# Flamingo layer with gated cross-attention and routed experts: the block loop's second transposes and down products one block later, and twelve buffers

## The chip, the cores and the metric

The kernel runs on one core of one Trainium2 chip. The metric is the device time of one execution in microseconds (us). The kernel before was timed three times: 184.24 us in the median, 183.98 to 185.16.

## The reference

Eight sequences of 128 tokens, width 128. Cross-attention with 16 heads of 64 and an additive mask comes first, then a layer of experts: one shared, and the best two of eight for each token.

```python
x = x + tanh(g_xattn) * xattn(layernorm(x), ctx, ctx, mask, Wq, Wk, Wv, Wo)   # 16 heads
y = layernorm(x)
shared = (silu(y @ sg.T) * (y @ su.T)) @ sd.T                 # width 256 inside
probs = sigmoid(y @ router.T + bias)
scores, idx = top_k(probs, 2);  scores /= scores.sum(-1)
routed = sum over the two experts e of a token:
         score_e * ((silu(y @ gate_e) * (y @ up_e)) @ down_e)
x = x + tanh(g_ffn) * (shared + routed)
```

## The kernel before

All five engines run programs written out by hand; they meet through semaphores alone, and each engine works in the order of its program. Attention runs in four pairs of sequences. While it runs, GpSimd scatters each finished token's normalised row twice, once for each chosen expert, with an indirect DMA into a table in DRAM (`xs`), where each expert's rows lie together. A row carries 128 values, the place of its result and its weight (WIDTH is 132).

Then comes the block loop, on which the change falls. BLOCKS is 23: as many groups of 128 rows as the eight experts can need in the worst case. Which rows and which expert a block has is read from a small table in SBUF; blocks that the table does not need gather rows without tokens, and are worked like the others. The first five (EARLY) are full blocks that are known before the last tokens are routed. One block n goes through these stages:

- SyncE gathers 128 rows into a buffer `xg` (`gather`, L290 to L293), as one DMA at an address read from the table.
- TensorE transposes them (`block_transpose`, L638), ScalarE copies the high part (`block_hi`, L852), VectorE makes the low part (`block_lo`, L1244).
- TensorE makes gate and up in three passes of 512 columns (`block_gate_up`, with L328 to L330). Two PSUM banks (`s_bank`) alternate.
- ScalarE applies silu (`block_silu`, L858), VectorE multiplies (`block_hidden`, L1251).
- TensorE transposes the product in two halves (`block_hidden_transpose`, L654), into the one bank `hT_bank`; VectorE copies it out (`block_hidT`, L1257).
- TensorE makes the down product (`block_down`, L663, four matmul instructions), into the one bank `y_bank`; ScalarE scales it with the row's weight into `y_sb` (`block_y`, L864).
- GpSimd scatters the result rows to `ys` in DRAM (L1449), an indirect DMA whose places come with the gathered rows; a row without a token is left out. Its semaphore is `y_out`.

The loop in program order on TensorE is L673 to L686: in step n the transpose of block n+2, gate-up of n+1, the down product of n-1, the second transposes of n. The expert's weights are addressed by a register, loaded in L591. ScalarE's step (L869 to L880) is high part n+2, silu n+1, result n-1; VectorE's (L1268 to L1283) is copy of n-1, low part n+2, product n+1. Work of the shared expert stands between: one unit before the loop, one in step 3, two after the loop (L687 to L695), each with silu (L831) and product (L1203).

The buffers `xg` and `y_sb` and the semaphores `in_xg` and `y_out` go in a ring of IN_FLIGHT = 8: the gather of block n waits until the scatter of block n-8 has landed (L292). After its gathers SyncE reads eight quotas from SBUF (L309, made by `quota_steps` on VectorE): how often each of the eight `y_out` must have been raised until the last block with tokens has landed. Then it waits for them (L314) and reads the results back in four DMAs (L223). VectorE adds the shared expert (L1209) and the rows (L1290) into `x_sb`, GpSimd sums the two rows of a token for the last two quarters (L1455), and four DMAs store the output (L228).

Of the kernel before, what the change touches and what calls it, by code (L numbers as in the profile page):

```python
# [35 lines left out]
LAST = len(ROUTED) - 1  # L36
SEEN = 6
EARLY = (SEEN * P * TOP_K - E_ROUTED * (P - 1)) // P + 1
PAD_ROWS = SLOTS // P // 5
IN_FLIGHT = 8  # L40
FEWEST = TOKENS * TOP_K // P // IN_FLIGHT
EPS = 1e-5
HUGE = 3.0e38
# [12 lines left out]
def build(nc, x, ctxT, mask, wqT, wkT, wvT, woT, gu, down, routerT, rows, ident, before, out):  # L56
    with ExitStack() as stack:
        def sb(name, shape, dt=F32):
            return stack.enter_context(nc.sbuf_tensor(name, shape, dt))
# [66 lines left out]
        hotsum = sb("hotsum", [P, E_ROUTED], BF16)  # L126
        at = sb("at", [P, 2, TOP_K, E_ROUTED])
        slot = sb("slot", [P, B, TOP_K], U32)
        more, quotas = sb("more", [P, IN_FLIGHT]), sb("quotas", [P, IN_FLIGHT], I32)
        total, share = sb("total", [P, B]), sb("share", [P, B])  # L130
        exists, upto, below = sb("exists", [P, CANDIDATES]), sb("upto", [P, CANDIDATES]), sb("below", [P, CANDIDATES])
# [1 line left out]
        full, early = sb("full", [P, CANDIDATES]), sb("early", [P, CANDIDATES])  # L133
        table_f, table = ([sb(f"{n}{i}", [P, 2], t) for i in range(2)] for n, t in (("table_f", F32), ("table", I32)))

        xg = [sb(f"xg{i}", [P, WIDTH]) for i in range(IN_FLIGHT)]
        xg_hi, xg_lo = ([sb(f"xg_{n}{i}", [P, P], F32R) for i in range(2)] for n in ("hi", "lo"))
        sil, hid = ([kT_flat[:, a + i * I_FFN:a + (i + 1) * I_FFN] for i in range(2)] for a in (1024, 1536))
        hidT = [v_sb[0][:, i * I_FFN:(i + 1) * I_FFN].rearrange("p (c t) -> p c t", c=2) for i in range(2)]
# [93 lines left out]
        @block.sync  # L233
        def _(sp):
            def load_w(name, src, half):
                cols = slice(half * 512, (half + 1) * 512)
                sp.dma_start(w_raw[name][:, cols], src[:, cols]).then_inc(in_w[name][half], 16)

            sp.dma_start(x_sb[:, 0:2, :], x[:, 0:2, :]).then_inc(in_x0, 16)
            load_w("k", wkT, 0)  # L240
            sp.dma_start(ctx_sb[:, 0:2 * P], ctxT[:, 0:2 * P]).then_inc(in_ctx0, 16)
            load_w("q", wqT, 0)
            load_w("k", wkT, 1)
            load_w("q", wqT, 1)
            sp.dma_start(x_sb[:, 2:B, :], x[:, 2:B, :]).then_inc(in_x, 16)
            sp.dma_start(mask_sb[0][:], mask[0]).then_inc(in_mask[0], 16)
            load_w("v", wvT, 0)
            load_w("v", wvT, 1)
            sp.dma_start(ctx_sb[:, 2 * P:], ctxT[:, 2 * P:]).then_inc(in_ctx, 16)
            sp.dma_start(mask_sb[1][:], mask[1]).then_inc(in_mask[1], 16)  # L250
            sp.dma_start(wo_sb[:], woT).then_inc(in_wo, 16)
            sp.dma_start(router_sb[:], routerT).then_inc(in_router, 16)
            sp.dma_start(before_sb[:], before).then_inc(in_before, 16)
            sp.dma_start(rows_sb[:], rows.partition_broadcast(P)).then_inc(in_rows, 16)

            def load_expert(e):
                if 2 <= e < EXPERTS - 1:
                    sp.wait_ge(wlo_ready["kqv"[(e - 2) // 2]][(e - 2) % 2], 1)
                if e == EXPERTS - 1:
                    sp.wait_ge(gulo_ready, 1)  # L260
                sp.dma_start(staged[e], gu[e]).then_inc(in_gu[e], 16)

            for e in range(EXPERTS - 1):
                load_expert(e)
            sp.dma_start(down_sb[:], down).then_inc(in_down, 16)

            def clear(part):
                rows = slice(part * PAD_ROWS, (part + 1) * PAD_ROWS)
                sp.dma_start(xs.rearrange("(p r) c -> p r c", p=P)[:, rows, :], pad[:]).then_inc(in_pad, 16)

            sp.wait_ge(pad_ready, 2)
            clear(0)
            clear(1)
            load_expert(EXPERTS - 1)
            for p in range(1, PAIRS):
                for i in range(2):

                    sp.wait_ge(ttr_done, HEADS * (2 * p + i - 1))
                    sp.dma_start(mask_sb[i][:], mask[2 * p + i]).then_inc(in_mask[i], 16)
                    if p == 1:  # L280
                        clear(2 + i)
                if p == 1:
                    clear(4)

            def find(n):
                late = n >= EARLY
                row = n - EARLY * late
                return sp.value_load(table[late][row:row + 1, 0:1]).with_bounds(min_val=0, max_val=CANDIDATES)

            def gather(n, c):  # L290
                if n >= IN_FLIGHT:
                    sp.wait_ge(y_out[n % IN_FLIGHT], 16 * (n // IN_FLIGHT))  # L292
                sp.dma_start(xg[n % IN_FLIGHT][:], xs[bass.ds(c * P, P), :]).then_inc(in_xg[n % IN_FLIGHT], 16)  # L293

            sp.wait_ge(table_ready, 1)
            found = [find(n) for n in range(EARLY)]
            sp.wait_ge(scattered[0], 16 * SEEN * TOP_K)
            for n in range(EARLY):
                gather(n, found[n])
            sp.wait_ge(table_ready, 2)  # L300
            found += [find(n) for n in range(EARLY, IN_FLIGHT)]
            sp.wait_ge(scattered[1], 16 * (B - SEEN) * TOP_K)
            for n in range(EARLY, IN_FLIGHT):
                gather(n, found[n])
            for n in range(IN_FLIGHT, BLOCKS):
                gather(n, find(n))

            def quota(i):
                return sp.value_load(quotas[0:1, i:i + 1], min_val=16 * FEWEST, max_val=16 * (FEWEST + 1))  # L309

            sp.wait_ge(quota_ready, 2)
            due = [quota(i) for i in range(IN_FLIGHT)]
            for i in range(IN_FLIGHT):
                sp.wait_ge(y_out[i], due[i])  # L314
            for n in range(4):
                load_y(sp, n)
            store_out(sp, 0)
            store_out(sp, 2)
            for i in range(IN_FLIGHT):
                sp.wait_ge(y_out[i], 16 * len(range(i, BLOCKS, IN_FLIGHT)))  # L320
            sp.wait_ge(out_sem, 64)
# [3 lines left out]
        def _(pe):  # L325
# [347 lines left out]
            for n in range(BLOCKS):  # L673
                if n + 2 == EARLY:
                    pe.wait_ge(h_done, 1)
                    shared_pass(1, 0)
                    shared_pass(1, 1)
                if n + 2 < BLOCKS:
                    block_transpose(n + 2)
                if n + 1 < BLOCKS:  # L680
                    block_gate_up(n + 1, experts[n + 1])
                if n + 2 < BLOCKS:
                    experts[n + 2] = block_expert(n + 2)
                if n:
                    block_down(n - 1, experts.pop(n - 1))
                block_hidden_transpose(n)  # L686
            pe.wait_ge(xglo_ready, BLOCKS)  # L687
            shared_pass(2, 0)
            block_down(BLOCKS - 1, experts[BLOCKS - 1])
            shared_pass(2, 1)  # L690
            pe.wait_ge(hid_ready, BLOCKS)
            shared_pass(3, 0)
            shared_pass(3, 1)
            down_step(0)
# [4 lines left out]
        def _(act):  # L699
# [127 lines left out]
            def silu(unit):  # L827
                act.wait_ge(gu_done, unit + 1)
                if unit >= 2:
                    act.wait_ge(h_done, unit - 1)  # L830
                act.activation(silu_sb[:, unit % 2, :], shared_banks[unit][0][:], ACT.Silu).then_inc(silu_done, 1)  # L831
# [37 lines left out]
            for n in range(BLOCKS):  # L869
                if n + 2 < BLOCKS:  # L870
                    block_hi(n + 2)
                if n + 1 < BLOCKS:
                    block_silu(n + 1)
                if n:
                    block_y(n - 1)
                if n == 0:
                    silu(0)
                if n + 2 == EARLY:
                    silu(1)
            block_y(BLOCKS - 1)  # L880
            for unit in range(2, 4):
                silu(unit)
# [5 lines left out]
        def _(dve):  # L888
# [208 lines left out]
            def quota_steps():  # L1097

                beyond = float(IN_FLIGHT * FEWEST - EARLY) + 0.5
                dve.tensor_scalar(more[:], iota_sb, beyond, upto[:, CANDIDATES - 1:], ALU.add, ALU.is_le).then_inc(quota_ready, 1)  # L1100
                dve.wait_ge(quota_ready, 1)
                dve.tensor_scalar(quotas[:], more[:], 16.0, 16.0 * FEWEST, ALU.mult, ALU.add).then_inc(quota_ready, 1)

            def run(steps, count):
# [161 lines left out]
            run(last_table, 3)  # L1266
            block_hidden(0)
            for n in range(BLOCKS):  # L1268
                if n:
                    block_hidT(n - 1)  # L1270
                run(last_table, 1)
                if n + 2 < BLOCKS:
                    block_lo(n + 2)
                if n == 1:
                    hidden(0)
                run(last_table, 1)
                if n + 1 < BLOCKS:
                    block_hidden(n + 1)
                run(last_table, 1)
                if n + 1 == EARLY:  # L1280
                    hidden(1)
                if n == 2 * EARLY:
                    quota_steps()  # L1283
# [211 lines left out]
```

## Time and profile before

| | |
|---|---|
| profiled execution, its own time | 184.24 us |
| its span, first to last instruction | 182.4 us |
| TensorE (PE) busy, matmuls | 164.9 us, 90% |
| weight loads (PEld) | 139.3 us, 76% |
| VectorE (DVE) | 128.2 us, 70% |
| ScalarE (ACT) | 108.7 us, 60% |
| GpSimd (POOL) | 110.0 us, 60% |
| granted TensorE clock, mean | 0.996 |
| DMA | 17.34 MB, 95 GB/s on average |

Busy time is the time in which an engine has an instruction running. Matmuls overlap in the pipeline, and their ends are modelled, so a TensorE that reads as 90% busy can still be waiting inside; the idle time of the weight loads (PEld) is then the better sign. SPq is SyncE's own queue, on which issues of DMAs show. In a row, `out<-in` names the tiles without their buffer numbers: `v` and `kT` are reused in the block loop for the transposed product and for silu and product, `pt` for `hT_bank` and `y_bank`, `probsT` for `y_sb`, `s_even` and `s_odd` for the two gate-up banks.

### The profile page before, as it was taken

What the parts mean: (1) busy time and instruction counts of PE and PEld (TensorE: products, weight loads), DVE (VectorE), ACT (ScalarE), POOL (GpSimd) and SP (SyncE); (2) the same over time, 40 slices, a digit from 0 to 9 for tenths busy, and PEclk for the clock granted to TensorE, in tenths of its full rate; (3) what the DMA queues carried; (4) which work ended last, traced back from release to release, by engine and by line L of the source; (5) the groups of instructions that cost most, each with busy time, mean ns of one, the idle gap of its engine ahead of it and who ended that gap; (6) DMA issues with size and microseconds to landing.
All of it is one profiled execution on the core that took longest, in us unless ns stands there. A gap on an engine that the chain in (4) does not pass through costs nothing.

```text
span 182.4 us, 4677 instructions
## 1 busy us (share of the span) xinstructions
PE 164.9 (90%) x1412; PEld 139.3 (76%) x1412; DVE 128.2 (70%) x613; ACT 108.7 (60%) x403; POOL 110.0 (60%) x139
## 2 busy tenths in 40 slices
PE   7899889999999999999999998988899988798880
PEld 7787669987889996889996878766587866576770
DVE  2789978657897768787769787777946666456273
ACT  4557997478579277579277587515545545455310
POOL 3675799846695824965625956585445654465622
PEclk9999999999999999999999999999999999999998
DMA  5999993900000000001000000013122222221173
GB/s 152 280 356 394 412 403 141 398 2 4 16 0 18 0 5 0 31 18 44 0 4 0 20 15 31 15 48 95 38 79 67 71 59 64 59 55 38 32 222 115
DMA packets 11096, 17.34 MB, mean 95 GB/s; under 512 B 2076, under 2 KB 6946, under 8 KB 10945
## 3 DMA queue, kind: packets, MB, share of 16 engines
q1 hardware_dynamic: 9504, 14.59, 23.7%
q0 software_dynamic: 1280, 2.20, 3.7%
q8 instruction: 12, 0.20, 0.5%
q10 hardware_dynamic: 288, 0.26, 0.4%
q14 instruction: 12, 0.09, 0.1%
HBM read 9.99 MB, written 7.51 MB: 96 GB/s over the span
## 4 chain that ended last, share of the span: by engine, by line
PE 60%; DVE 14%; ACT 8%; POOL 6%; issue 5%; DMA 3%; another core or an unknown queue 1%; SPq 1%; DVEq 0%; POOLq 0%
PE misc L408 7%; PE pt L663 6%; PE s_even L371 6%; PE o_bank L397 6%; ACT probs L727 5%; PE pt L654 4%; PE proj_q L328 3%; PE pt L382 3%; PE proj_k L328 3%; DMA wq_raw<-wqT 3%; DVE probs L939 3%; PE proj_k L330 2%; PE proj_k L329 2%; PE proj_q L330 2%; PE proj_q L329 2%
## 5 line engine op out<-in xcount | busy, mean ns | idle before, releaser
L727 ACT ACTIVATE probs<-probs,negmax 128x128 f32<-128x128 f32 x128 | 50.0, 395 | 8.5 <-DVE negmax L939 8.5
L1340 POOL TENSOR_TENSOR probs<-probs,rinv 128x512 f32<-128x512 f32 x32 | 33.1, 1045 | 25.7 <-DVE rinv L953 25.5
L1449 POOL DMA_INDIRECT ys<-probsT,xg x23 | 22.5, 979 | 20.9 <-ACT probsT L864 11.8
L727 ACT ACTIVATION_READ_ACCUMULATOR probs<-probs,negmax 128x1 f32 x128 | 24.4, 191 | 0.0
L1370 POOL DMA_INDIRECT xs<-xrow,slot x16 | 16.3, 1019 | 7.4 <-issue 4.8
L939 DVE CUSTOM_DVE_ANT_0 probs<-s_even,mask 128x128 f32<-128x128 f32 x64 | 18.1, 283 | 3.6 <-issue 3.6
L663 PEld LDWEIGHTS pt<-down_sb,v 128*128 128x128 f32 x92 | 12.1, 190 | 11.2 <-issue 11.1
L382 PE MATMUL pt<-ident_sb,probs 128*128 128x128 f32 x128 | 17.6, 277 | 2.3 <-POOL probs L1340 1.1
L663 PE MATMUL pt<-down_sb,v 128*128 x92 | 15.7, 294 | 4.4 <-DVE v L1257 3.8
L371 PE MATMUL s_odd<-kT,qT 64*128 64x128 f32 x128 | 18.5, 285 | 0.0
L371 PE MATMUL s_even<-kT,qT 64*128 64x128 f32 x128 | 18.5, 284 | 0.0
L939 DVE CUSTOM_DVE_ANT_0 probs<-s_odd,mask 128x128 f32<-128x128 f32 x64 | 18.1, 284 | 0.0
L382 PEld LDWEIGHTS pt<-ident_sb,probs 128*128 128x128 f32 x128 | 14.0, 141 | 4.4 <-issue 2.7
L716 ACT COPY qT<-proj_q 128x512 f32<-128x512 f32 x12 | 7.1, 588 | 16.8 <-PE proj_q L330 16.8
L371 PEld LDWEIGHTS s_even<-kT,qT 64*128 64x128 f32 x128 | 15.4, 187 | 2.1 <-issue 1.4
L397 PE MATMUL o_bank<-probsT,v 128*64 128x128 f32 x240 | 16.4, 279 | 0.0
L371 PEld LDWEIGHTS s_odd<-kT,qT 64*128 64x128 f32 x128 | 15.4, 187 | 0.0
L397 PEld LDWEIGHTS o_bank<-probsT,v 128*64 128x64 f32 x240 | 12.8, 136 | 3.4 <-issue 2.5
L408 PE MATMUL misc<-wo_sb,oT 128*128 128x128 f32 x112 | 14.3, 280 | 1.0 <-DVE oT L961 1.0
L408 PEld LDWEIGHTS misc<-wo_sb,oT 128*128 128x128 f32 x112 | 13.0, 192 | 2.0 <-DVE oT L961 1.7
L864 ACT ACTIVATE probsT<-pt,xg 128x128 f32<-128x128 f32 x23 | 8.4, 367 | 9.8 <-PE pt L663 6.8
L1257 DVE COPY v<-pt 128x256 f32<-128x256 f32 x23 | 9.7, 422 | 4.4 <-PE pt L654 3.6
(287 smaller groups left out, 454.4 us busy)
## 6 DMA issues: line engine op xcount, KB each, us to landing
xs<-pad SPq DMA_DIRECT2D x5, 858.0 KB, 5.6
xg<-xs SPq DMA_DIRECT2D x23, 66.0 KB
down_sb<-down SPq DMA_DIRECT2D x1, 1152.0 KB, 8.8
probs<-ys SPq DMA_DIRECT2D x4, 256.0 KB, 4.2
gu_raw<-gu SPq DMA_DIRECT2D x3, 256.0 KB, 5.8
wk_raw<-wkT SPq DMA_DIRECT2D x2, 256.0 KB, 3.9
wq_raw<-wqT SPq DMA_DIRECT2D x2, 256.0 KB, 5.2
mask<-mask SPq DMA_DIRECT2D x8, 64.0 KB, 2.0
```

Source lines behind the costliest of these rows:

```text
L328: pe.matmul(dst, a_hi, b_hi, start=True, stop=False)
L371: mm = pe.matmul(s_bank[odd][:, j * P:(j + 1) * P], qT[rows, 4 * half + j, i * P:(i + 1) * P], kT[rows, 4 * half + j, i * P:(i + 1) * P], ...
L382: mm = pe.transpose(pt_bank[u][:, j * P:(j + 1) * P], probs[:, r, 4 * u + j, :], ident_sb[:])
L397: mm = pe.matmul(o_of.get(g, o_bank)[DK * odd:DK * (odd + 1), j * P:(j + 1) * P], v_sb[i][:, h * DK:(h + 1) * DK], probsT[:, half, 2 * j + ...
L408: mm = pe.matmul(misc[:, 0:P], oT[:, c // 4, c % 4, :], wo_sb[:, c, :], start=(c == 0), stop=(c == CHUNKS - 1))
L663: mm = pe.matmul(y_bank[:, 0:P], hidT[n % 2][:, c, :], down_sb[:, bass.ds(e * I_FFN + c * P, P)], start=(c == 0), stop=(c == 1))
L727: e = act.activation(probs[:, r, l, :], probs[:, r, l, :], ACT.Exp, bias=negmax[:, r, l:l + 1], scale=-1.0, accum_out=rowsum[:, r, l:l + 1])
L939: dve.tensor_tensor_reduce(probs[:, r, l, :], s_bank[l % 2][:, (l // 2) * P:(l // 2 + 1) * P], mask_sb[r // 2][:], -1.0, HUGE, ALU.add, AL ...
L1257: dve.tensor_copy(hidT[n % 2][:].rearrange("p c t -> p (c t)"), hT_bank[:, 0:I_FFN]).then_inc(hidT_ready, 1)
L1340: pool.tensor_tensor(quad, quad, rinv[:, r, 4 * u:4 * u + 4].unsqueeze(2).to_broadcast([P, 4, P]), ALU.mult).then_inc(norm_done, 1)
L1370: pool.indirect_dma_start(out=xs, out_offset=bass.IndirectOffsetOnAxis(ap=slot[:, b, k:k + 1], axis=0), in_=xrow[:, b, k, :], in_offset=No ...
L1449: pool.indirect_dma_start(out=ys, out_offset=bass.IndirectOffsetOnAxis(ap=xg[n % IN_FLIGHT][:, P:P + 1].bitcast(U32), axis=0), in_=y_sb[n ...
```

## The change

On TensorE, the steps from 4 on take the second transposes of block n-1 and the down product of n-2, behind gate-up; the steps up to 3 (FIRST) stay as they were, but for the second transposes of block 3, which move to step 4. The results of blocks follow on ScalarE one step later, and VectorE's copy moves behind the low part, ahead of the product. After the loop the last transposes and two down products are laid between the shared passes. The ring is 12 long: gathers and results have twelve buffers, the gathers in the tiles `xn` and `ctx_sb` of the attention stage, which the loop does not need otherwise. The first eight gathers (AHEAD) are issued as before; those of blocks 8 to 11 then follow without a wait for a scatter. Quotas are twelve, and are compared in units of rows against `edges` instead of `iota_sb`, with one VectorE operation more.

```diff
+FIRST = EARLY - 2
+AHEAD = EARLY + 3
-IN_FLIGHT = 8
+IN_FLIGHT = 12
...
-        xg = [sb(f"xg{i}", [P, WIDTH]) for i in range(IN_FLIGHT)]
+        homes = [xn.rearrange("p b d -> p (b d)"), ctx_sb]
+        each = IN_FLIGHT // 2
+        xg = [homes[i // each][:, (i % each) * WIDTH:(i % each + 1) * WIDTH] for i in range(IN_FLIGHT)]
...
-            found += [find(n) for n in range(EARLY, IN_FLIGHT)]
+            found += [find(n) for n in range(EARLY, AHEAD)]
...
-            for n in range(IN_FLIGHT, BLOCKS):
+            for n in range(AHEAD, BLOCKS):
                 gather(n, find(n))
...
-                if n:
+                if n > FIRST:
+                    block_hidden_transpose(n - 1)
+                if 1 <= n <= FIRST:
                     block_down(n - 1, experts.pop(n - 1))
-                block_hidden_transpose(n)
+                if n < FIRST:
+                    block_hidden_transpose(n)
+                if n > FIRST + 1:
+                    block_down(n - 2, experts.pop(n - 2))
             pe.wait_ge(xglo_ready, BLOCKS)
             shared_pass(2, 0)
-            block_down(BLOCKS - 1, experts[BLOCKS - 1])
+            block_hidden_transpose(BLOCKS - 1)
+            block_down(BLOCKS - 2, experts.pop(BLOCKS - 2))
             shared_pass(2, 1)
-            pe.wait_ge(hid_ready, BLOCKS)
+            block_down(BLOCKS - 1, experts.pop(BLOCKS - 1))
             shared_pass(3, 0)
...
-                if n:
+                if 1 <= n <= FIRST:
                     block_y(n - 1)
+                if n > FIRST + 1:
+                    block_y(n - 2)
...
+            block_y(BLOCKS - 2)
             block_y(BLOCKS - 1)
...
-                dve.tensor_scalar(more[:], iota_sb, beyond, upto[:, CANDIDATES - 1:], ALU.add, ALU.is_le).then_inc(quota_ready, 1)
+                dve.tensor_scalar(limit[:], upto[:, CANDIDATES - 1:], float(P), None, ALU.mult).then_inc(quota_ready, 1)
                 dve.wait_ge(quota_ready, 1)
+                dve.tensor_scalar(more[:], edges[:, 0:IN_FLIGHT], beyond * P, limit[:], ALU.add, ALU.is_le).then_inc(quota_ready, 1)
+                dve.wait_ge(quota_ready, 2)
...
-                if n:
+                if 1 <= n <= FIRST:
                     block_hidT(n - 1)
                 run(last_table, 1)
...
                 run(last_table, 1)
+                if n > FIRST:
+                    block_hidT(n - 1)
                 if n + 1 < BLOCKS:
                     block_hidden(n + 1)
```

## Rows read from the trace of the kernel before

**Rows 1.** The page's fourth part: the chain that ended last, shares of the span.

```profile
PE 60%; DVE 14%; ACT 8%; POOL 6%; issue 5%; DMA 3%; another core or an unknown queue 1%; SPq 1%; DVEq 0%; POOLq 0%
```

**Rows 2.** Waits, 128 to 172 us: engine, line, what ended them; total us, times, longest.

```profile
PEld pt L663 <- issue: 11.1, 22, 1.7
...
PE pt L663 <- DVE v L1257: 3.8, 6, 1.3
```

**Rows 3.** Timeline of step 8: start, length, engine, line, operation [idle before <- releaser].

```profile
142.86 0.27 PE L638 MATMUL o_bank<-ident_sb,xg 128*128 128x128 f32 x1
...
143.07 0.42 DVE L1257 COPY v<-pt 128x256 f32<-128x256 f32 x1
...
143.62 0.52 PEld L663 LDWEIGHTS pt<-down_sb,v 128*128 128x128 f32 x4 [0.22 <-issue]
143.68 0.66 PE L663 MATMUL pt<-down_sb,v 128*128 x4
...
144.06 0.25 PEld L654 LDWEIGHTS pt<-ident_sb,kT 128*128 128x128 f32 x2
144.18 0.38 PE L654 MATMUL pt<-ident_sb,kT 128*128 128x128 f32 x2
...
144.38 0.37 ACT L864 ACTIVATE probsT<-pt,xg 128x128 f32<-128x128 f32 x1
144.39 0.27 PE L638 MATMUL misc<-ident_sb,xg 128*128 128x128 f32 x1
```

**Rows 4.** Timeline, 154 to 157 us, around a stall.

```profile
154.37 0.40 PE L330 MATMUL s_odd<-gu_lo,xg_hi 128*128 x1
...
154.91 0.98 POOL L1449 DMA_INDIRECT ys<-probsT,xg  x1 [0.55 <-issue]
...
155.44 0.27 PE L638 MATMUL misc<-ident_sb,xg 128*128 128x128 f32 x1
...
156.37 0.38 ACT L858 ACTIVATE kT<-s_odd 128x256 f32<-128x256 f32 x1 [1.96 <-remote]
```

**Rows 5.** Timeline of GpSimd: two scatters that follow each other closely.

```profile
152.02 0.98 POOL L1449 DMA_INDIRECT ys<-probsT,xg  x1 [1.59 <-ACT probsT L864]
153.38 0.98 POOL L1449 DMA_INDIRECT ys<-probsT,xg  x1 [0.38 <-issue]
```

**Rows 6.** Timeline of TensorE: a wait in step 5, then step 6, 21 and later.

```profile
139.01 0.71 PE L663 MATMUL pt<-down_sb,v 128*128 x4 [0.34 <-DVE v L1257]
...
139.78 0.27 PE L638 MATMUL o_bank<-ident_sb,xg 128*128 128x128 f32 x1
...
166.85 0.48 PE L328 MATMUL s_even<-gu_hi,xg_hi 128*128 x1
...
167.73 0.71 PE L663 MATMUL pt<-down_sb,v 128*128 x4
...
169.26 0.71 PE L663 MATMUL pt<-down_sb,v 128*128 x4 [0.60 <-issue]
...
173.41 1.95 PE L582 MATMUL proj_k<-down_sb,qT 128*128 128x128 f32 x16
```

**Rows 7.** Waits of SyncE's queue, 120 to 183 us.

```profile
SPq L293 <- DMA ys<-probsT,xg: 7.3, 7, 2.4
...
SPq L314 <- DMA ys<-probsT,xg: 4.6, 1, 4.6
```

**Rows 8.** Timeline, 162 to 180 us: the last gather, the last results, their read-back and sums.

```profile
162.41 0.33 SPq L293 DMA_DIRECT2D xg<-xs  x1
...
169.61 0.98 POOL L1449 DMA_INDIRECT ys<-probsT,xg  x1 [0.58 <-issue]
...
172.41 1.38 SPq L223 DMA_DIRECT2D probs<-ys  x4
...
177.23 1.62 POOL L1455 TENSOR_TENSOR probs<-probs 128x256 f32<-128x256 f32 x2 [3.58 <-DMA probs<-ys]
...
178.96 0.76 DVE L1290 TENSOR_TENSOR x_sb<-probs,x_sb 128x256 f32<-128x256 f32 x2
```

More of the change, by code:

```diff
@@ L128, in build @@
         slot = sb("slot", [P, B, TOP_K], U32)
+        limit = sb("limit", [P, 1])
         more, quotas = sb("more", [P, IN_FLIGHT]), sb("quotas", [P, IN_FLIGHT], I32)
@@ L300, in _ @@
             sp.wait_ge(table_ready, 2)
-            found += [find(n) for n in range(EARLY, IN_FLIGHT)]
+            found += [find(n) for n in range(EARLY, AHEAD)]
             sp.wait_ge(scattered[1], 16 * (B - SEEN) * TOP_K)
-            for n in range(EARLY, IN_FLIGHT):
+            for n in range(EARLY, AHEAD):
                 gather(n, found[n])
-            for n in range(IN_FLIGHT, BLOCKS):
+            for n in range(AHEAD, BLOCKS):
                 gather(n, find(n))
@@ L309, in quota @@
                 return sp.value_load(quotas[0:1, i:i + 1], min_val=16 * FEWEST, max_val=16 * (FEWEST + 1))
-            sp.wait_ge(quota_ready, 2)
+            sp.wait_ge(quota_ready, 3)
             due = [quota(i) for i in range(IN_FLIGHT)]
```

## The prediction

> **What bounds the kernel now.** I read the chain that ended last first: TensorE holds 60% of it [rows 1], and its last third is the loop over 23 blocks of routed tokens. The question is then what TensorE waits for in that loop. The waits between 128 and 172 us name one place, the down products of line 663: their weight loads stand idle 11.1 us in 22 of 23 blocks, and the part of it that could be traced was ended by VectorE's copy of the transposed hidden rows (3.8 us in six waits) [rows 2]. One step without a disturbance shows how. The copy runs from 143.07 to 143.49, the down product's first load starts at 143.62, after 0.22 us in which no weights were loaded: the loads idled for the copy. The transposes that the copy needs stand at the end of the step before, so transposes, copy, down product, transposes form a ring, and this ring is the step: 1.53 us from one gather transpose (142.86) to the next (144.39) [rows 3].
>
> The second thing to see is what breaks that pace. From step 6 (139.78) to the last gate-up (166.85) the loop needs 27.07 us for 15 steps, 4.1 us more than 15 × 1.53 [rows 6]. One of four stalls stands in [rows 4]: TensorE's gate-up product ends at 154.77 by its row, ScalarE's silu starts at 156.37, 1.6 us late, and a scatter of GpSimd lies over the gap (154.91 to 155.89) and ends 0.48 us before it is over. All four look so (each cost about 1 us); 19 other scatters do no harm. TensorE's own next instructions start on time meanwhile (155.44). I read it as TensorE's signals arriving late, not as TensorE standing still.
>
> **The change, part by part.** Letters: T gather transpose, G gate-up, H second transposes, D down product. Before, a step is T(n+2), G(n+1), D(n-1), H(n). After, from step 4 on, it is T(n+2), G(n+1), H(n-1), D(n-2).
>
> *Pace.* The copy between H(n-1) and D(n-1) now has T, G and H of the next step as cover. Costs by [rows 3]: T and G 0.82 (142.86 to 143.68), D 0.44 (its loads, 143.62 to 144.06), H 0.21 (144.18 to 144.39), together 1.47 without the wait. Bounds for the new step: 1.36, the closest two scatters have followed each other [rows 5], and 1.53, no gain. I take 1.49, nearest to the sum, as the loads run ahead of the matmuls and the whole 0.22 was never lost. Gain: 15 × 0.04 = 0.6 us (0 to 2.5).
>
> *Stalls.* Today a late signal hits a ring without slack. Afterwards the tightest distance is the single bank of the down products: its scaling by ScalarE ended at 144.75, 1.07 after D began at 143.68 [rows 3], and the next D begins a step of 1.49 later, a slack of 0.42. A stall of 1 us then costs 0.6. Saved: 4 × 0.42 = 1.7 us (0 to 4.1).
>
> The row gives TensorE's end as 154.77, and TensorE starts on time after it. The Trainium skill, page Perfetto Trace Analysis, section Tensor Engine Instruction, says that this end is estimated from the instruction's size, while the start is observed and the signal follows an acknowledgement of the writes. By the row the array ran on and slack absorbs 1.7 us; by the rule it may itself have been held, and nothing is absorbed (the third rival).
>
> *Into the new order.* In steps 3 to 5 one H (0.21), one D (0.44) and the 0.34 us that D(4) waits for its copy [rows 6] drop out ahead of T(8): 1.0 us earlier. H and D are paid back in the tail.
>
> *Tail on TensorE.* Before, from G(22) at 166.85 to the shared down product at 173.41: 6.56 us, with a wait of 0.60 in it [rows 6]. After: G 0.71 (0.82 less T's 0.11), four D 1.76, three H 0.63, four shared passes of the same shape as G 2.84, and some 0.4 of waiting in step 22, where H(21) and D(20) follow their copies closely (0 to 0.7): 6.34. Gain 0.2.
>
> *Tail of the result rows.* The read-back of the rows waits for the last block that holds tokens. That is block 20: there is one scatter a block, and the third from last, block 20's, starts at 169.61; the read starts at 172.41, 2.8 us after it, and the scatters of blocks 21 and 22 come one step and two steps later, too late for that read to have waited for them [rows 8]. D(20) stands 0.88 after G(22) now (167.73) [rows 6]; after, behind H, D, H and 0.4 of waiting, 1.97. So this path **loses 1.1 us** against the loop. It is as tight as TensorE's: GpSimd's sums wait for the read-back (3.58 us idle), run 177.23 to 178.85, and the last add on VectorE, half of the 0.76 row, starts at about 179.3 [rows 8]. That leaves 0.4 of slack; I use 0.3 (0 to 0.5).
>
> *Twelve buffers.* A gather waits for the scatter of block n-12 instead of n-8: four steps sooner, less the step by which results are late. SyncE's seven waits for scatters (7.3 us) [rows 7] mostly go. Gain 0, since the waits that [rows 2] come from show no TensorE wait ended by a gather. Without the buffers the later results would push gathers by a step. The homes of the buffers move no instruction. SyncE loads 12 quotas instead of 8: from its last gather (162.41) to the read at 172.41 it has 10.0 us, 4.6 of them idle in its one long wait there [rows 7, 8], so eight cost at most 5.4 and four more 2.7, inside the 4.6. VectorE's one extra quota operation works on one number a partition and is bounded by the copy's 0.42 [rows 3]; it falls in step 10, behind that step's copy and beside gate-up. Cost 0 (0.4 at worst). ScalarE takes the results of block n-2 behind the same silu; its last silus wait for the last result, but their consumer on TensorE has the first shared down product (1.95 us) [rows 6] as cover.
>
> **Sum.** TensorE's path: 1.0 + 0.6 + 1.7 + 0.2 = 3.5 earlier. Path of the rows: 1.0 + 0.6 + 1.7 - 1.1 + 0.3 = 2.5 earlier, and this one now ends last. The profiled execution took 184.24 us (span 182.4 and 1.84 around it), which is also the median of the three runs: 184.24 - 2.5 = **181.7 us**.
>
> **Rivals.** (1) Forecast, 0.45; its own range 180.6 to 182.9. (2) Stalls vanish: with another order TensorE's signals fall between the scatters, or the slack takes them whole: 2.4 more, 179.3. For it, 19 of 23 scatters are harmless now; against it, the scatters stay 23, in the same place after D. 0.17. (3) TensorE is held itself and no stall is absorbed: 181.7 + 1.7 = 183.4. Against it speak the starts of [rows 4]; for it, that all of its signals come late. 0.19. (4) The change does not do what it says: D's 0.22 is TensorE's own preparation of an address, not the copy, so neither pace nor slack is won: 1.0 - 1.1 + 0.3 = 0.2, 184.0. For it: the idle loads carry "issue" as their end [rows 2]; against it, the load follows the copy by 0.13. 0.08. (5) Slower: the address of (4) costs in a second place. G too addresses its weights by a register and now follows D and one T without H's cover. If 0.25 opened ahead of each G, the step would be 1.74: 15 × 0.25 = 3.75, 185.4; with the stalls unabsorbed, 187.1. It decides from 1.66 a step on (2.5 / 15 more than 1.49). Against it: G's first load follows T's at once today, though H is only 0.21 of cover. 0.11, most of it beyond 1%.
>
> **How the numbers follow.** The range holds (1), (3), (4) and nearly all of (2): 179.3 from the stalls, 184.1 from no pace and no absorption. Left out are (5) and little else. 1% (1.84 us) is about what a measurement here can tell from no change; faster by more means under 182.4: most of (1) and (2), 0.6. Within 1%: (3), (4), the edges of (1) and (5), 0.31. Slower: 0.09.
>
> **What would show it.** Right: the down loads' idle time of 11.1 us mostly gone; undisturbed steps near 1.49; scatters still 23 with a few gaps on ScalarE of 1 us or more, whose cost in the pace of T is smaller; GpSimd's sums waiting longer for the read-back than for TensorE; the read-back 2.2 to 2.8 us earlier than 172.41. Wrong: idle loads moved to line 328; steps of 1.53; gaps that TensorE's starts follow one to one. I would be wrong mostly by the stalls: 4.1 us of them hang on a cause that I infer from four places.

## The result and the profile after

The changed kernel is **slower by half a per cent**: 185.02 us in the median (183.62 to 186.05, 42 runs) against 183.92 us (182.88 to 185.56, 42 runs), a ratio of 1.0052 with a 95% interval of 1.0034 to 1.0070. The forecast was 181.7 us. The profiled execution took 184.58 us, with a span of 182.8 us (182.4 before).

The idle loads, the first thing that the prediction went for, are mostly gone, as it said. In the waits of the changed kernel from 128 to 172 us (engine, line, what ended them; total us, times, longest) the down products (L668 now) have 4.2 us in 7 blocks where [rows 2] had 11.1 in 22:

```profile
POOL ys L1467 <- ACT probsT L875: 15.0, 8, 2.6
ACT probsT L875 <- PE pt L668: 11.7, 17, 1.4
...
PEld pt L668 <- issue: 4.2, 7, 0.9
PEld pt L659 <- issue: 4.0, 4, 1.4
...
DVE v L1273 <- remote: 3.3, 2, 1.6
...
PE pt L668 <- ACT probsT L875: 2.0, 4, 0.7
```

The stalls are not gone. This is GpSimd's timeline in the changed kernel (start, length, engine, line, operation [idle before <- releaser]), the scatters of blocks 6 to 14:

```profile
145.32 0.98 POOL L1467 DMA_INDIRECT ys<-probsT,ctx_sb  x1 [1.63 <-ACT probsT L875]
146.67 0.98 POOL L1467 DMA_INDIRECT ys<-probsT,ctx_sb  x1 [0.38 <-issue]
148.15 0.98 POOL L1467 DMA_INDIRECT ys<-probsT,ctx_sb  x1 [0.50 <-issue]
150.90 0.98 POOL L1467 DMA_INDIRECT ys<-probsT,ctx_sb  x1 [1.77 <-ACT probsT L875]
152.36 0.98 POOL L1467 DMA_INDIRECT ys<-probsT,ctx_sb  x1 [0.48 <-issue]
153.84 0.98 POOL L1467 DMA_INDIRECT ys<-probsT,ctx_sb  x1 [0.49 <-issue]
156.45 0.98 POOL L1467 DMA_INDIRECT ys<-probsT,xn  x1 [1.64 <-ACT probsT L875]
158.01 0.98 POOL L1467 DMA_INDIRECT ys<-probsT,xn  x1 [0.58 <-issue]
159.48 0.98 POOL L1467 DMA_INDIRECT ys<-probsT,xn  x1 [0.49 <-issue]
```

Read the spacings: three scatters at 1.35 to 1.56 us, then 2.6 to 2.8, three more, and so on. The third of each three has a stall over it. One of them, in the whole core's timeline of the changed kernel:

```profile
153.07 0.39 PE L335 MATMUL s_odd<-gu_lo,xg_hi 128*128 x1
...
153.84 0.98 POOL L1467 DMA_INDIRECT ys<-probsT,ctx_sb  x1 [0.49 <-issue]
...
154.49 0.39 ACT L869 ACTIVATE kT<-s_odd 128x256 f32<-128x256 f32 x1 [1.22 <-PE s_odd L335]
...
154.55 0.40 PE L335 MATMUL s_even<-gu_lo,xg_hi 128*128 x1
...
155.24 0.42 DVE L1273 COPY v<-pt 128x256 f32<-128x256 f32 x1 [1.65 <-remote]
...
155.81 0.41 PE L659 MATMUL pt<-ident_sb,kT 128*128 128x128 f32 x2 [0.87 <-DVE v L1273]
```

The gate-up product ends at 153.46 by its row, and silu starts at 154.49; the second transposes start at 153.31 and VectorE's copy of them at 155.24, 1.93 us later; in undisturbed steps it starts 0.42 us after them. TensorE's other instructions start on time until 154.55 and then wait for that copy. Two of the four stalls in the loop end so (150.25 and 155.81); in the other two (144.79 and 161.50) the down product waits for ScalarE's scaling of the result before it, as in this piece of the chain (start, length, what):

```profile
160.89 0.38 ACT probsT L875
161.26 0.24 issue
161.50 0.71 PE pt L668 x4
```

From T to T the four steps with a stall take 2.49, 2.74, 2.70 and 2.42 us, the others 1.475. A fifth stall falls into the tail.

### The profile page after: what moved, and what is told of

It is laid out like the page before. It is cut to its first block, busy times and chain, and to the rows that moved or that the text cites. A ratio compares the mean times of both kernels' runs of the same rounds, so it can differ in the third digit from the quotient of the medians.

```text
span 182.8 us, 4690 instructions
## 1 busy us (share of the span) xinstructions
PE 163.7 (90%) x1412; PEld 139.0 (76%) x1412; DVE 127.6 (70%) x614; ACT 107.8 (59%) x403; POOL 110.0 (60%) x139
## 4 chain that ended last, share of the span: by engine, by line
PE 54%; DVE 12%; ACT 9%; POOL 7%; DMA 6%; issue 6%; another core or an unknown queue 2%; SPq 1%; DVEq 0%; POOLq 0%; ACTq 0%
PE misc L413 7%; PE s_even L376 6%; PE pt L668 6%; PE o_bank L402 6%; ACT probs L738 5%; PE proj_q L333 3%; PE pt L387 3%; PE proj_k L333 3%; DVE probs L953 3%; DMA wq_raw<-wqT 3%; PE proj_k L335 2%; PE proj_k L334 2%; PE proj_q L335 2%; PE proj_q L334 2%; DMA probs<-ys 2%
## 5 line engine op out<-in xcount | busy, mean ns | idle before, releaser
L1467 POOL DMA_INDIRECT ys<-probsT,xn x12 | 11.8, 982 | 13.3 <-ACT probsT L875 9.8
L668 PE MATMUL pt<-down_sb,v 128*128 x92 | 14.8, 284 | 2.2 <-ACT probsT L875 2.0
L1467 POOL DMA_INDIRECT ys<-probsT,ctx_sb x11 | 10.8, 980 | 8.5 <-ACT probsT L875 5.1
L668 PEld LDWEIGHTS pt<-down_sb,v 128*128 128x128 f32 x92 | 12.1, 191 | 4.5 <-issue 4.2
```

The costliest lines, as they stand in the source:

```text
L668: mm = pe.matmul(y_bank[:, 0:P], hidT[n % 2][:, c, :], down_sb[:, bass.ds(e * I_FFN + c * P, P)], start=(c == 0), stop=(c == 1))
L1467: pool.indirect_dma_start(out=ys, out_offset=bass.IndirectOffsetOnAxis(ap=xg[n % IN_FLIGHT][:, P:P + 1].bitcast(U32), axis=0), in_=y_sb[n ...
```

## Where the time went

| stretch | before | after | forecast change | change |
|---|---|---|---|---|
| T(8) starts | 139.78 | 138.42 | -1.0 | -1.36 |
| T(8) to G(22): 15 undisturbed steps | 15 x 1.53 | 15 x 1.475 | -0.6 | -0.8 |
| stalls in them | 4.1 | 4.4 | -1.7 | +0.3 |
| G(22) to the shared down product | 6.56 | 8.14 | -0.2 | +1.58 |
| shared down product starts | 173.41 | 173.05 | -3.5 | -0.36 |
| read-back of the rows issued | 172.41 | 173.35 | -2.2 to -2.8 | +0.94 |

The tail on TensorE in the changed kernel:

```profile
164.91 0.48 PE L333 MATMUL s_even<-gu_hi,xg_hi 128*128 x1
...
166.21 0.41 PE L659 MATMUL pt<-ident_sb,kT 128*128 128x128 f32 x2 [0.36 <-issue]
167.03 0.71 PE L668 MATMUL pt<-down_sb,v 128*128 x4 [0.41 <-ACT probsT L875]
...
168.39 0.71 PE L668 MATMUL pt<-down_sb,v 128*128 x4 [0.43 <-ACT probsT L875]
...
173.05 1.95 PE L587 MATMUL proj_k<-down_sb,qT 128*128 128x128 f32 x16
```

The path of the rows now ends last, as forecast, but late. This is the chain of the changed kernel from block 19's scatter on (start, length, what); block 20's goes out at 170.27, against 169.61 in [rows 8]:

```profile
168.91 3.08 DMA ys<-probsT,ctx_sb
...
172.62 0.71 SPq L319
...
173.75 3.91 DMA probs<-ys
...
177.74 0.78 POOL probs L1473
```

## The experiments

Theory S: the scatters that GpSimd issues withhold TensorE's signals, and the gain is lost there. Theory P: TensorE's own sequencer, with its register loads, is late. Ratios are to the kernel before, run on the same chip.

**1. Which instruction?** *sync_store* replaces GpSimd's scatter in the loop by a plain store of SyncE; *fixed_expert* takes the register load out of TensorE:

```
-  pool.indirect_dma_start(out=ys, out_offset=..., in_=y_sb[n % IN_FLIGHT][:], ...)   # sync_store
+  sp.dma_start((ys if n < 16 else spare)[rows, :], y_sb[n % IN_FLIGHT][:])
-  return pe.value_load(table[late][row:row + 1, 1:2])                               # fixed_expert
+  return n % E_ROUTED
```

> The changed kernel, but each block's 128 result rows go to DRAM as one plain DMA issued by SyncE, in block order instead of by place (the placing of the rows is left out); GpSimd issues nothing in the block loop. Theory S (some scatter issues of GpSimd withhold TensorE's signals until about 0.45 us after their end, and this is what takes the gain of the change): the gaps in the loop vanish, the step is 1.475 us throughout, the last gate-up starts 4 us sooner against step 6 (22.1 us for 15 steps instead of 26.5), the kernel takes 179 to 181.5 us. Theory P (TensorE's own sequencer, with its register loads and addresses, withholds them): five gaps of about 1 us stay, 184 to 185.5 us.

> The changed kernel, but TensorE takes expert n mod 8 for block n from the program instead of reading it from the table (the choice of the expert is left out): no register load and no address arithmetic on TensorE in the loop. Theory S: the gaps stay, every third scatter or so, 15 steps take 26 to 27 us. Theory P: they vanish, 15 steps take 22.1 us, the kernel 180 to 181.5.

*fixed_expert* took 184.88 us (one run) and kept the stalls, one every third scatter: theory P falls. *sync_store* took 185.73 us (1.0128, 1.0062 to 1.0194), and the time alone would have sunk theory S too. Its trace says otherwise: not one gap over 0.3 us on TensorE from T(8) to G(22). The end had moved elsewhere. SyncE's loads of the twelve quotas stood behind its last store, 0.55 us each, as its chain shows:

```profile
166.30 0.38 ACT probsT L888
166.69 0.32 SPq L314
...
167.07 0.27 SPq L327
...
167.65 0.27 SPq L327
```

They ran until 173.5, and the read-back went out at 174.04. So the next two were built without those loads; *half_scatter* lets GpSimd scatter the even blocks and SyncE store the odd ones.

> SyncE stores the 21 blocks that hold rows with plain transfers (GpSimd scatters none; the placing of the rows and the last two blocks' results are left out), and the waits ahead of the read-back are for constants, so the twelve register loads that stood behind the last store in the first such kernel (166.69 to 173.09 us there) are gone. Theory S (the scatters that GpSimd issues hold TensorE's signals, and what is lost is lost there): steps of 1.47 us with no gap over 0.5 us from the 8th to the 22nd, last matmul at about 171 us instead of 176.8, the end 5.3 us behind it: 177.5 to 179.5 us in all. Rival (the stalls are worth little, another path ends last): 182 or more.

> GpSimd scatters the eleven even blocks, SyncE stores the odd ones with a plain transfer (their placing is left out; the scratch rows are filled with zeros in the attention phase), constant waits ahead of the read-back. If a scatter does harm only where two others went out less than about 1.6 us apart before it (the rate decides): no gap over 0.5 us among the steps, 177.5 to 180 us. If each scatter does harm with a chance of its own (5 of 23 in the changed kernel): two or three such gaps, 179.5 to 182 us.

*store_const*: 178.08 us, 0.9775 (0.9718 to 0.9833). *half_scatter*: 178.78 us (one run, before at 182.08). Both run T at 1.47 without a break; in *half_scatter* eleven scatters do nobody harm, 2.94 us apart:

```profile
153.28 0.27 PE L655 MATMUL o_bank<-ident_sb,ctx_sb 128*128 128x128 f32 x1
154.74 0.27 PE L655 MATMUL misc<-ident_sb,ctx_sb 128*128 128x128 f32 x1
156.21 0.27 PE L655 MATMUL o_bank<-ident_sb,ctx_sb 128*128 128x128 f32 x1
157.68 0.27 PE L655 MATMUL misc<-ident_sb,ctx_sb 128*128 128x128 f32 x1
```

Eleven scatters with five chances in 23 each would have shown two or three stalls, though none at all would still happen by luck about once in 15 times; part 4 tests it harder. In *store_const* SyncE stores blocks of the same 64 KB, 1.47 us apart, and nothing stalls: it is not the mere traffic of the result rows. Theory S holds.

**2. The parts of the change.** *buf12* has the twelve buffers in the old order, *order8* the new order with eight buffers (`IN_FLIGHT = 8`).

> The kernel before with the twelve buffers, their homes and quotas alone; TensorE, ScalarE and VectorE in the old order. Theory S: no gather was waited for by TensorE before, so 183.5 to 184.4 us, with about four gaps, as before. A rival in which the buffers' homes or the earlier gathers are what costs: 184.6 to 185.5, as with the whole change.

> The changed order with the ring of 8 buffers instead of 12 (homes in the attention tiles kept). With twelve, the gather of the last block is issued 8.0 us before its transpose; four steps of 1.77 later it is 0.9 us ahead and some 2 us of landing make TensorE wait about 1 us for gathers here and there. Theory S: 185.5 to 188 us. If the pace is set by how often scatters can follow each other, and not by TensorE, the gathers' lateness is absorbed by the gaps: 184.5 to 185.5.

*buf12*: 183.85 us, 1.0005 (0.997 to 1.0039), so buffers, homes and quotas cost nothing. *order8*: 185.37 us, 1.0124 (1.005 to 1.0197); its stalls are waits of T for its gather:

```profile
PEld misc L643 <- DMA xn<-xs: 2.4, 3, 1.1
```

The loss belongs to the order. Without the buffers it looks larger, but the interval overlaps that of the whole change, and the time falls at the edge between the two ranges expected; that the buffers are needed is read from these waits alone.

**3. Shorter or rarer?** *double* gives the second transposes and down products a second PSUM bank each, so less waits behind a held signal. *paced* does the opposite of tuning: it adds an idle matmul to each step.

```
+  pe.matmul(d_bank[1][:, 0:P], warm[:], warm[:], start=True, stop=True)   # paced, steps 5 to 22
+  hT_of = lambda n: proj_bank["k"] if n > EARLY and n % 2 == 0 else pt_bank[0]   # double
+  y_of_block = lambda n: proj_bank["q"] if n > EARLY and n % 2 == 0 else pt_bank[1]
```

> The new order, with a second PSUM bank each for the second transposes and for the down products from block 6 on, so that a transposed block need not have been copied out before the next, nor a result read out. If what a stall costs is what waits behind the held signals: each of the five stalls is 0.4 us shorter, the four down products of the tail come 0.9 us apart instead of 1.36, the last matmul and the read-back come 1.5 to 2.5 us earlier: 182 to 183.5 us. If it is the scatters' pace that sets the end: more or longer stalls take it back, 184 to 185 us.

> The new order with one idle matmul of 128 columns (0.22 us) added to each of the steps 5 to 22, so that an undisturbed step is 1.69 us instead of 1.475. If the scatters' pace sets the loop (1.85 us each in the mean): the gaps shrink or get rarer as the step grows, and the time stays within 0.8 us of the changed kernel's 185.0. If TensorE's own work sets it, with stalls added to it: 18 x 0.22 = 3.9 us later, 188 to 189 us.

*double*: 183.39 us, 1.0086 (1.0046 to 1.0127). The stalls of the loop cost 3.0 us instead of 4.4 (steps of 2.37, 2.39, 1.81 and 2.15 us among them), two more waits, of 0.48 and 0.76 us, lie in the tail, and the time is no better than the change's. *paced*: 182.53 us, 1.003 (0.9996 to 1.0064): 0.22 us more work in each step, no gap at all, and no slower than the change. The three that follow take half that matmul (*paced_half*), the same in the old order (*before_paced*), and eight useful matmuls in place of idle ones (*paced_down*: the shared expert's first down product out of the tail).

> As the paced kernel, the idle matmul of 64 columns instead of 128, so that a step is about 1.59 us instead of 1.69. If scatters do no harm at this spacing: no gap over 0.5 us in the loop, the scatter of block 20 comes 17 x 0.10 = 1.7 us earlier than in the paced kernel (168.37 us there), and the time is 1.0 to 1.8 us below it, a ratio to the kernel before of 0.993 to 0.998. If the spacing that does no harm lies above 1.59 us: gaps are back, two to five of them, and the ratio is 1.003 or more.

> The kernel before, old order and 8 buffers, with an idle matmul of 64 columns at the end of each step from 5 on: a step of 1.64 us instead of 1.53. If the old order's four gaps (0.6 to 1.3 us) come from the scatters' spacing too: they go or are two at most, 16 x 0.11 = 1.8 us of filler against 3 to 4 us of gaps, ratio 0.988 to 0.998. If they do not: the filler is added, ratio 1.008 to 1.012.

> As the paced kernel, but eight of its idle matmuls are the eight of the shared expert's first down product, which leave the tail (1.78 us there). If the sums of the read-back rows end last in the paced kernel (its chain ends with them, the shared down product 0.1 us before): 0 to 0.5 us below the paced kernel, ratio 0.999 to 1.003. If TensorE's tail ends last: 1.5 us or more below it, ratio 0.995 or less.

*paced_half*: 182.0 us, **0.9899** (0.9844 to 0.9954). *before_paced*: 182.3 us, **0.9921** (0.9888 to 0.9954). Both beat both kernels, and in both the stalls are gone (the step of *paced_half* came out at 1.65 us and not the 1.59 expected, so it tells nothing of 1.59); so the old order's stalls came from the same cause, and once they are out the two orders differ by less than these runs can tell. *paced_down*: 182.93 us, 0.9957 (0.9928 to 0.9986), between the two ranges expected. It does not settle what ends last: with the first shared product out of the way the second waited 1.41 us for its input, and TensorE was done at 175.03, as in *paced* (175.10). GpSimd in *paced_half*:

```profile
153.03 0.98 POOL L1468 DMA_INDIRECT ys<-probsT,ctx_sb  x1 [0.67 <-issue]
154.68 0.98 POOL L1468 DMA_INDIRECT ys<-probsT,xn  x1 [0.68 <-issue]
156.32 0.98 POOL L1468 DMA_INDIRECT ys<-probsT,xn  x1 [0.67 <-issue]
157.98 0.98 POOL L1468 DMA_INDIRECT ys<-probsT,xn  x1 [0.68 <-issue]
```

**4. The scatters' spacing or TensorE's pace?** In *paced* both change together. *pool_paced* leaves TensorE alone and puts a fill on GpSimd behind each scatter:

```
+  pool.wait_ge(spaced, n)
+  pool.memset(pad[:, 0, 0:P], 0.0).then_inc(spaced, 1)     # 0:4 in pool_512, 0:3 in pool_384
```

> The changed kernel with a fill of 128 columns on GpSimd behind each scatter, so that scatters that follow each other at once come 1.6 to 1.65 us apart instead of 1.36; TensorE's order is untouched. If the spacing of the scatters decides (theory S): no gap over 0.5 us on TensorE, whose steps stay at 1.475 us and whose last matmul comes 3 us or more earlier than in the changed kernel (176.8 us), while the scatters run behind and the last that counts comes at 167.5 to 168.5 us: a ratio to before of 0.988 to 1.0. If what decides is how fast TensorE itself gives its signals (a rival to S): the gaps stay, five of them, ratio 1.005 or more.

184.0 us, 1.0039 (0.9995 to 1.0083), stalls as ever. But the fill of 0.23 us had found room in the 0.38 us that GpSimd leaves between two scatters anyway (157.48 between scatters at 156.52 and 157.88), so it spaced nothing and told nothing. Longer fills, and from the other side a shorter idle matmul (*paced_bf*):

> The changed kernel with a fill of 512 columns (about 0.53 us) on GpSimd behind each scatter. In the fill of 128 columns the next scatter began 0.17 us behind the fill, so the scatters cannot come closer than 0.97 + 0.53 + 0.17 = 1.67 us; TensorE's order is untouched, its undisturbed step stays 1.475. Theory S with the spacing as what decides: no gap over 0.5 us, the scatter of block 20 at 139.8 + 17 x 1.67 = 168.2 us, TensorE's last matmul at 171 to 172 us; ratio to before 0.985 to 0.995. Rival (TensorE's own pace beside any scatter decides): the gaps stay every third step, ratio 1.003 or more.

> As pool_512 with 384 columns (0.42 us): scatters no closer than 1.56 us. If the harm begins below this spacing: no gap, block 20's scatter at 166.3 us, ratio 0.975 to 0.987. If between 1.56 and 1.65: gaps every four to six scatters as in the kernel before, ratio 0.993 to 1.004.

> As paced_half, the idle matmul in bfloat16 (one pass instead of two, 0.06 to 0.11 us): a step of 1.55 to 1.59 us. No gaps: block 20's scatter 1.0 to 1.5 us earlier than in paced_half (167.54 us), ratio 0.980 to 0.986. With gaps every four to six scatters: 0.993 to 1.004.

*pool_512* decides it. TensorE runs at 1.475 us a step to the end of the loop with no gap, and its tail ends 5.4 us earlier than after the change; but the scatters, 1.685 us apart, run behind it, and the time is 183.03 us, 1.0045 (1.0015 to 1.0076). The gaps, TensorE's end (171.36) and block 20's scatter (168.65) came about as expected; the ratio did not. As 1.685 is not 1.475, the scatters drift along TensorE's steps, so the missing stalls are no lucky position of the scatters in the step; and *pool_paced* had the fill without the spacing, and stalled. The timeline of *pool_512*:

```profile
154.88 0.27 PE L643 MATMUL misc<-ident_sb,ctx_sb 128*128 128x128 f32 x1
...
156.34 0.27 PE L643 MATMUL o_bank<-ident_sb,ctx_sb 128*128 128x128 f32 x1
...
160.68 0.48 PE L333 MATMUL s_even<-gu_hi,xg_hi 128*128 x1
...
165.28 0.98 POOL L1467 DMA_INDIRECT ys<-probsT,ctx_sb  x1 [0.17 <-issue]
...
166.97 0.98 POOL L1467 DMA_INDIRECT ys<-probsT,ctx_sb  x1 [0.17 <-ACT probsT L875]
...
167.63 1.95 PE L587 MATMUL proj_k<-down_sb,qT 128*128 128x128 f32 x16
...
168.65 0.98 POOL L1467 DMA_INDIRECT ys<-probsT,ctx_sb  x1 [0.16 <-issue]
...
171.06 1.76 SPq L228 DMA_DIRECT2D probs<-ys  x4
```

*pool_384* (1.58 us apart, no wait above 0.3 us but three steps that are 0.2 to 0.4 longer): 181.27 us, 0.9933 (0.9895 to 0.9971). *paced_bf* (1.54 us apart, a gap of 0.43 us in the loop and one of 1.05 us in the tail): 183.02 us, 1.0017 (0.9974 to 1.0061). *pool_384* stayed above the ratio expected without gaps, *paced_bf* lies in the range expected with them.

**5. Can the last scatters go closer?** Three versions drop the fill from block 16 on (`if n < 16:`), with 384 or 448 columns, and *spaced_double* adds the second banks.

> As pool_384 (fill of 384 columns, scatters 1.58 us apart), the fill left out from block 16 on. Block 20's result is there at 164.98 us in pool_384 and its scatter goes out at 166.58, so up to 0.8 us of the 1.6 between them can go (0.77 is what a scatter takes to begin after its result). If the scatters' stream sets the end: 0.5 to 0.9 us below pool_384, ratio to before 0.986 to 0.992. If scatters at 1.36 us hold the last steps and the tail again: 0.996 or more.

> As spaced_384 with 448 columns: spacing 1.63 us up to block 16, without the two small delays (0.3 to 0.4 us) that TensorE's steps had at 1.58. The scatter of block 16 comes 13 x 0.05 = 0.65 us later than in spaced_384, the last ones catch up at 1.36: 0 to 0.5 us above spaced_384, ratio 0.988 to 0.995, and the runs lie closer together if the small delays differ from run to run.

> As spaced_448 with the second PSUM bank for the second transposes and the down products of the kernel 'double' (which alone was 0.9 per cent slower than before). If the scatters' stream sets the end once it is spaced: the result rows of the last blocks are ready up to 1 us earlier but wait for the stream, within 0.3 us of spaced_448. If the single bank's 1.355 us ring sets it: 0.5 to 1 us below spaced_448, ratio 0.982 to 0.988.

0.9956 (0.9925 to 0.9986), 0.9935 (0.9907 to 0.9964) and 0.9973 (0.9946 to 0.9999): nothing beyond *pool_384*. The last scatters, 1.28 us apart, held the tail, as I read it: in *spaced_double* TensorE's second shared down product waits 3.48 us, while in *pool_512*, spaced to the end, it follows the first at once (169.41 after 167.63).

Put side by side, from the traces, one row says most:

| kernel | scatters apart in undisturbed steps, us | gaps of 0.4 us or more on TensorE, T(8) to G(22) | scatter 20 at | span | ratio |
|---|---|---|---|---|---|
| before | 1.53 | 4 | 169.61 | 182.4 | 1 |
| after | 1.47 | 4, and 1 in the tail | 170.27 | 182.8 | 1.0052 |
| double | 1.47 | 4 | 168.73 | 181.1 | 1.0086 |
| paced_bf | 1.54 | 1, and 1 in the tail | 168.50 | 181.4 | 1.0017 |
| pool_384 | 1.58 | 0 | 166.58 | 179.2 | 0.9933 |
| before_paced | 1.65 | 0 | 167.27 | 180.3 | 0.9921 |
| paced_half | 1.65 | 0 | 167.54 | 180.3 | 0.9899 |
| pool_512 | 1.685 | 0 | 168.65 | 181.0 | 1.0045 |
| paced | 1.69 | 0 | 168.37 | 180.7 | 1.003 |

In all nine the span ends 12.3 to 13.0 us behind the scatter of block 20. The end hangs on when that scatter has gone out, not on how early TensorE is done: in *pool_512* TensorE was 5.4 us ahead, and it did not help. (Each profile is one execution. Profiles and ratios were taken on several chips, and the order of the profiles within a per cent is not that of the ratios. Rows that lie within half a per cent of each other are not told apart here. On these chips the kernel before takes 181.92 to 183.98 us in the median; its one profile shows four stalls, and how many it has on the faster chips is open.)

## Why the prediction was wrong

- **Into the new order**: 1.36 us earlier instead of 1.0. Right in kind.
- **Pace**: 1.475 us instead of 1.49. The ring was the copy's, and rival 4 is out: the down loads' idle time fell with the copy's cover.
- **Stalls** ("a slack of 0.42. A stall of 1 us then costs 0.6. Saved: 4 × 0.42"): the step that failed, by 2 us in the loop. There were four stalls before and four after, so the miss is what each costs: 1.1 us (4.4 / 4) instead of 0.6. In two of them TensorE stopped where the prediction looked, at the down products' bank, but the slack there is about 0.2 us. The prediction's sum ended with ScalarE's scaling, and another 0.24 us lies between that end and the next D (161.26 to 161.50): undisturbed, 0.65 from D to the scaling, 0.37 for it and 0.24 make 1.26 against a step of 1.475. The scaling came 1.14 and 1.07 us late, and nearly all of it was paid. In the other two it stopped at the single bank of the second transposes: the copy came 1.65 and 1.51 us later than its usual 0.42, more than the 1 us counted on, and the slack of about 0.5 us there (1.475 less 0.42 to the copy, 0.42 for it and 0.15 on to the next transposes) took only a part of it. *double* gives both a second bank, and its stalls cost 3.0 instead of 4.4.
- **What the stalls depend on.** They were taken as a fixed four of some 1 us, but they answer the scatters' spacing: five with the tail at 1.47 us, none from 1.65. The rows were there: I read a pair at 1.36 us [rows 5] as how close scatters may follow, and called 19 of 23 harmless, where the harmful ones were each the last of two to four close ones.
- **Tail on TensorE**: 8.14 us instead of 6.34. A fifth stall is in it, about 1.2 us: undisturbed, in *pool_512*, the tail is 6.95 (160.68 to 167.63). The other 0.6 us is a sum that was too small: half of it stands ahead of D(20), which starts 2.26 us after G(22) there (162.94) and not 1.97, as it waits for the scaling of D(19) in the one bank.
- **Tail of the result rows**: the step "1.97", behind which "this path loses 1.1 us", failed too. Block 20's down product was moved behind two more products as said, but it starts 3.48 us after G(22) (164.91 to 168.39), for the fifth stall and the bank, so the path loses 2.6 us. The read-back stood 0.94 us later instead of 2.2 to 2.8 earlier. Part of that is SyncE itself: by the order of its waits the one for block 20 was over at 172.47, and a later one, for a block long landed, held it 0.71 us from 172.62, with the last scatters going out, before it could issue the read.
- **Twelve buffers** at no cost: right (*buf12*). Without them gathers come late, as said (*order8*).
- **Rivals.** (3), no stall absorbed at 183.4, came nearest in kind: it was right that the stalls save nothing, and did not have the fifth one or the late rows. (5), the slower one at 185.4, is nearest in time, by luck: G's loads wait only 0.6 us in one block. That TensorE's signals reach the other engines late, and not only that its rows end early, is shown by the waits behind them. The Trainium skill, page Perfetto Trace Analysis, section Tensor Engine Instruction, says that a matmul's row has an estimated end. This trace agrees so far that a silu began 1.03 us after such an end, where 0.03 to 0.04 is usual. Whether the array itself pauses meanwhile, no run here tells.

What is shown: the scatters cause the stalls (no scatters, no stalls, with plain stores at the same pace), and their spacing, not TensorE's pace, decides (*pool_512*). What stays open: by which path the scatters hold the signals of TensorE, whether by their issue or by their transfer, and why the border lies between 1.54 and 1.65 us.

## What to carry to other kernels

Where one engine's gaps lie under another engine's instructions, ask what the gaps do when the pace changes before counting them as a fixed sum: list the suspect's starts and look at the spacing ahead of each gap. A stream that does harm when it runs too close is best spaced on purpose, by its own engine or by a little filler, and then tuned to the closest harmless spacing. When a test removes a suspect and the time does not move, look at its trace before dropping the theory: in *sync_store* the stalls were gone and 6.5 us of register loads had taken their place.

## What the runs showed of the hardware

- Indirect scatters of 128 rows by GpSimd hold TensorE's signals once three follow each other at 1.35 to 1.56 us: in the four stalls of the changed kernel's loop VectorE's copy began 0.8 to 1.65 us late and ScalarE's scaling 1.1 to 1.3. In the kernel before, at 1.36 to 1.57 us, it takes two to four; at 1.58 steps are at most 0.4 us longer, from 1.65 on next to none (one step of *before_paced* was 0.34 us longer).
- SyncE is held as well, in the one case seen here: 0.71 us in one of a row of waits that take 0.03 us each otherwise.
- After a wait TensorE can come back at the lower of its two clock levels. In *spaced_448* it idled 1.90 us behind the last scatters, and the second shared down product took 3.62 us instead of 1.95. Its table by stretch (length, busy time of PE, PEld, DVE, ACT, POOL; granted clock; DMA share; GB/s) has 0.54 there, near 1.2 of 2.4 GHz, and 1.00 earlier:

```profile
160.00:166.00 6.00, 5.76 (x38) 4.69 (x36) 3.04 (x9) 2.45 (x8) 4.90 (x6) 1.00 0.15 47
...
172.30:176.00 3.70, 3.62 (x16) 3.33 (x16) 2.26 (x6) 0.00 (x0) 1.68 (x2) 0.54 0.61 219
```
